# Two adapted layers in one kernel: tiles at multiples of 128 bytes, separate second blocks of the first row tiles, and another order of two loads

## The diff under test

- All tiles in SBUF begin at multiples of 128 bytes (before: 32, from a base at 64); the pitch of an `e_hl` half goes from 1168 to 1184 elements, and the column blocks from 400, 400, 360 to 416, 416, 328. The extended tiles begin 896 bytes ahead of `x_raw`.
- The second 128 columns of the first two W0 row tiles get loads and splits of their own, so that 768 columns remain for the last load instead of 896. The third k tile is also split in three pieces. In SyncE's queue the second k tile goes ahead of both remainders, and the remainder of the second row tile goes behind the third k tile.
- In each layer's first pass, form 5 of the ring is loaded ahead of the stack's rows, and form 6 ahead of B22's tokens.
- Some semaphores are merged (`d_bias`, `d_adapt`).

```diff
-OBW = -(-EXT // (16 * NOB)) * 16
+OBW = -(-EXT // (32 * NOB)) * 32
-E_PITCH = -(-EXT // 16) * 16
+E_PITCH = -(-EXT // 32) * 32
...
-        base = -(-nc.sbuf_base // 64) * 64
+        base = -(-nc.sbuf_base // 128) * 128
...
-                at[0] += -(-size // 32) * 32
+                at[0] += -(-size // 128) * 128
...
+        e_at = at[0]
+        at[0] += 7 * P
         x_at = at[0]
...
-            eng.dma_start(w0_raw[:, 0, 1, 0:P], w0[l, k_of(0), :, 0:P]).then_inc(S["d_w0h"], 16)
-            eng.dma_start(w0_raw[:, 1, 1, 0:P], w0[l, k_of(1), :, 0:P]).then_inc(S["d_w1h"], 16)
+            first, second = slice(0, P), slice(P, 2 * P)
+            eng.dma_start(w0_raw[:, 0, 1, first], w0[l, k_of(0), :, first]).then_inc(S["d_w0h"], 16)
+            eng.dma_start(w0_raw[:, 1, 1, first], w0[l, k_of(1), :, first]).then_inc(S["d_w1h"], 16)
+            eng.dma_start(w0_raw[:, 0, 1, second], w0[l, k_of(0), :, second]).then_inc(S["d_w0i"], 16)
+            eng.dma_start(w0_raw[:, 1, 1, second], w0[l, k_of(1), :, second]).then_inc(S["d_w1i"], 16)
...
-                sp.dma_start(w0_raw[:, 0, 1, P:D], w0[l, k_of(0), :, P:D]).then_inc(d_w0[0], 16)
                 pieces(1)
-                sp.dma_start(w0_raw[:, 1, 1, P:D], w0[l, k_of(1), :, P:D]).then_inc(d_w0[1], 16)
+                sp.dma_start(w0_raw[:, 0, 1, 2 * P:D], w0[l, k_of(0), :, 2 * P:D]).then_inc(d_w0[0], 16)
                 if l:
 
                     sp.wait_ge(S["pe_m"], done_at(g, W3, KH - 1))
-                for k in (4, 5, 6):
-                    load_e(l, k)
+                load_e(l, 4)
+                sp.dma_start(w0_raw[:, 1, 1, 2 * P:D], w0[l, k_of(1), :, 2 * P:D]).then_inc(d_w0[1], 16)
+                load_e(l, 5)
+                load_e(l, 6)
...
                 load_x(l, 0, B12)
+                load_ring(l, 0, 5)
                 first_stack(l)
                 sp.dma_start(bw_dram[l], bw_st[2 * LOW:P, :, :].bitcast(f32)).then_inc(S["d_bw"], 16)
-                load_ring(l, 0, 5)
+                load_ring(l, 0, 6)
                 load_x(l, 0, B22)
-                load_ring(l, 0, 6)
...
                     if i == 0:
-                        pe.wait_ge(S["w0h_lo"], 2 * l + r + 1)
+                        pe.wait_ge(S["w0h_lo"], 4 * l + r + 1)
                         if l:
                             pe.wait_ge(S["out_done"], 16 * (SUPER * l - 1) + (14, 16)[r])
                     elif i == 1:
+                        pe.wait_ge(S["w0h_lo"], 4 * l + 2 + r + 1)
+                    elif i == 2:
                         pe.wait_ge(S["w0_lo"], RT * l + r + 1)
                     elif r == 0:
-                        pe.wait_ge(S["e_lo"], (KT - 2) * l + i - 1)
+                        pe.wait_ge(S["e_lo"], (KT - 3) * l + i - 2)
                     for ob in range(NOB):
-                        if i < 2 and r == 0:
-                            pe.wait_ge(S["ep_lo"], 2 * NOB * l + i * NOB + ob + 1)
+                        if i < 3 and r == 0:
+                            pe.wait_ge(S["ep_lo"], 3 * NOB * l + i * NOB + ob + 1)
...
                 piece(0, 1)
                 piece(0, 2)
-                start(1)
+                start(1, 0)
+                start(0, 1)
+                start(1, 1)
+                for ob in range(NOB):
+                    piece(1, ob)
                 rest_of(0)
                 for ob in range(NOB):
-                    piece(1, ob)
+                    piece(2, ob)
                 rest_of(1)
```

More of the change, by code:

```diff
@@ L97, in fused_layers @@
         sem_names = (
-            "d_ids d_const d_w0h d_w1h d_w0a d_w0b d_lb d_adapt_a d_b d_scale d_b0 d_b1 d_bw "
+            "d_ids d_const d_w0h d_w1h d_w0i d_w1i d_w0a d_w0b d_lb d_adapt d_b d_bias d_bw "
             "w0h_hi w0h_lo w0_hi w0_lo ep_hi ep_lo e_hi e_lo lb_hi lb_lo acc_zero acc_half acc_done acc_hi acc_lo "
@@ L151, in fused_layers @@
         E_TILE = 2 * E_PITCH * 4
-        assert x_at + KT * E_TILE <= w0_at
-        e_hl = place("e_hl", [P, KT, 2, E_PITCH], f32r, x_at)
-        e_raw = place("e_raw", [P, KT, 2, E_PITCH], f32, x_at)
+        assert e_at + KT * E_TILE <= w0_at
+        e_hl = place("e_hl", [P, KT, 2, E_PITCH], f32r, e_at)
+        e_raw = place("e_raw", [P, KT, 2, E_PITCH], f32, e_at)
         ring_at = at[0]
@@ L178, in fused_layers @@
         hg = place("hg", [P, CH], f32)
-        acc_hl = place("acc_hl", [P, 2, EXT], f32r, at[0] - 5 * CH * 4)
-        assert 2 * EXT <= 5 * CH
+        acc_hl = place("acc_hl", [P, 2, E_PITCH], f32r, at[0] - 5 * CH * 4)
+        assert 2 * E_PITCH <= 5 * CH
         gates = place("gates", [P, TT, ER], f32, at[0] - CH * 4)
@@ L225, in freed @@
         def freed(nbytes):
-            return (nbytes - 1) // E_TILE + 1
+            return (x_at - e_at + nbytes - 1) // E_TILE + 1
         def tokens_in(eng, g, block, k):
@@ L313, in load_bias @@
             def load_bias(l):
-                sp.dma_start(b0_sb[:], b0[l]).then_inc(S["d_b0"], 16)
+                sp.dma_start(b0_sb[:], b0[l]).then_inc(S["d_bias"], 16)
                 sp.wait_ge(S["acc_zero"], l + 1)
-                sp.dma_start(acc[0:1, :], b1[l]).then_inc(S["d_b1"], 16)
+                sp.dma_start(acc[0:1, :], b1[l]).then_inc(S["d_bias"], 16)
             def store_forms(l, pair, places):
@@ L692, in piece, with start @@
                     k, (o, n) = E_ORDER[i], OB[ob]
-                    act.wait_ge(d_ep[i * NOB + ob], 16 * (l + 1))
+                    if i < 2:
+                        act.wait_ge(d_ep[i * NOB + ob], 16 * (l + 1))
+                    else:
+                        act.wait_ge(d_e[k], 16 * (l + 1))
                     nc.scalar.copy(e_hl[:, k, 0, o:o + n], e_raw[:, k, 1, o:o + n]).then_inc(S["ep_hi"], 1)
-                def start(r):
-                    act.wait_ge(S[("d_w0h", "d_w1h")[r]], 16 * (l + 1))
-                    nc.scalar.copy(w0_hl[:, r, 0, 0:P], w0_raw[:, r, 1, 0:P]).then_inc(S["w0h_hi"], 1)
+                def start(r, i):
+                    cols = slice(i * P, (i + 1) * P)
+                    act.wait_ge(S[(("d_w0h", "d_w1h"), ("d_w0i", "d_w1i"))[i][r]], 16 * (l + 1))
+                    nc.scalar.copy(w0_hl[:, r, 0, cols], w0_raw[:, r, 1, cols]).then_inc(S["w0h_hi"], 1)
                 def rest_of(r):
                     act.wait_ge(d_w0[r], 16 * KH * l + 16)
-                    nc.scalar.copy(w0_hl[:, r, 0, P:D], w0_raw[:, r, 1, P:D]).then_inc(S["w0_hi"], 1)
+                    nc.scalar.copy(w0_hl[:, r, 0, 2 * P:D], w0_raw[:, r, 1, 2 * P:D]).then_inc(S["w0_hi"], 1)
                 if l:
                     piece(0, 0)
-                    start(0)
+                    start(0, 0)
                 else:
-                    start(0)
+                    start(0, 0)
                     piece(0, 0)
@@ L711, in first @@
                 piece(0, 2)
-                start(1)
+                start(1, 0)
[3 more added lines that the diff above has]
+                    piece(1, ob)
                 rest_of(0)
                 for ob in range(NOB):
-                    piece(1, ob)
+                    piece(2, ob)
                 rest_of(1)
             def rest(l):
-                for k in E_ORDER[2:]:
+                for k in E_ORDER[3:]:
                     e_split(l, k)
@@ L756, in acc_split @@
                     act.wait_ge(S["hg_lo"], NCH * l)
-                nc.scalar.copy(acc_hl[:, 0, :], acc[:]).then_inc(S["acc_hi"], 1)
+                nc.scalar.copy(acc_hl[:, 0, 0:EXT], acc[:]).then_inc(S["acc_hi"], 1)
             def s_split(l, c):
@@ L892, in _ @@
                     if r == 5:
-                        act.wait_ge(S["d_adapt_a"], 16 * BATCH * (l + 1))
+                        act.wait_ge(S["d_adapt"], 32 * BATCH * (l + 1))
                         if l:
@@ L962, in e_split @@
                 k = E_ORDER[i]
-                dve.wait_ge(S["e_hi"], (KT - 2) * l + i - 1)
+                dve.wait_ge(S["e_hi"], (KT - 3) * l + i - 2)
                 sub(e_hl[:, k, 1, 0:EXT], e_raw[:, k, 1, 0:EXT], e_hl[:, k, 0, 0:EXT].bitcast(f32)).then_inc(S["e_lo"], 1)
@@ L968, in piece, with start @@
                     k, (o, n) = E_ORDER[i], OB[ob]
-                    dve.wait_ge(S["ep_hi"], 2 * NOB * l + i * NOB + ob + 1)
+                    dve.wait_ge(S["ep_hi"], 3 * NOB * l + i * NOB + ob + 1)
                     sub(e_hl[:, k, 1, o:o + n], e_raw[:, k, 1, o:o + n],
                         e_hl[:, k, 0, o:o + n].bitcast(f32)).then_inc(S["ep_lo"], 1)
[L973 to L976, removed]
+                def start(r, i):
+                    cols = slice(i * P, (i + 1) * P)
+                    dve.wait_ge(S["w0h_hi"], 4 * l + 2 * i + r + 1)
+                    sub(w0_hl[:, r, 1, cols], w0_raw[:, r, 1, cols],
+                        w0_hl[:, r, 0, cols].bitcast(f32)).then_inc(S["w0h_lo"], 1)
                 def rest_of(r):
                     dve.wait_ge(S["w0_hi"], RT * l + r + 1)
-                    sub(w0_hl[:, r, 1, P:D], w0_raw[:, r, 1, P:D],
```

(30 more changed lines are left out.)

## What the kernel has to compute

```python
def layer(x, W0, b0, A, B, scale, ids, W1, b1, router, lora_A, lora_B):
    y = x @ W0.T + b0 + scale[ids] * ((x @ A[ids].T) @ B[ids].T)      # rank 16, one adapter per batch entry
    p = softmax(y @ router.T)                                        # 8 experts
    w = top-2 of p, normalised to sum 1, 0 for the others
    h = einsum('td,erd->ter', y, lora_A)                             # rank 16 per expert
    return x + y @ W1.T + b1 + 2 * einsum('ter,eor,te->to', h, lora_B, w)
x = layer(layer(x, ...layer 0...), ...layer 1...)
```

## Baseline

| | before |
|---|---|
| measured time, median (3 runs) | 691.2 us (690.6 to 692.16) |
| profiled execution | 691.28 us, span 689.5 us |
| TensorE matmul busy | 683.0 us (99%), 3309 matmuls |
| VectorE / ScalarE / GpSimd busy | 420.1 / 232.3 / 260.9 us |
| DMA | 147.24 MB, mean 214 GB/s |
| fold matmuls, line 473 (high high), 128x400 and 128x360 | x432, mean 339 ns |
| fold matmuls, line 475 (low high) | x432, mean 338 ns |
| granted TensorE clock | 1.0 |

### Profiler output for the unedited kernel

How to read it: one execution, slowest core, us unless ns; L and a number is a source line. 1 busy time by engine, 2 the same in 40 slices (tenths; PEclk the granted TensorE clock), 3 DMA queues, 4 the chain that set the end, 5 groups by cost and what they waited for, 6 DMA issues and landing times.

```text
span 689.5 us, 9200 instructions
## 1 busy us (share of the span) xinstructions
PE 683.0 (99%) x3309; PEld 601.3 (87%) x3309; DVE 420.1 (61%) x697; ACT 232.3 (34%) x421; POOL 260.9 (38%) x217
## 2 busy tenths in 40 slices
PE   8999999999999999999999999999999999999997
PEld 7999999888888888888899999998788888888886
DVE  6564668777845484762573753896788437738423
ACT  6344245645221043220514244266342302422200
POOL 2372023045583150394134322030738525105920
PEclk9999999999999999999999999999999999999999
DMA  8255757993769844447832745789836886535633
GB/s 329 75 156 181 262 179 227 392 384 121 239 206 348 287 121 155 124 149 250 308 134 78 248 154 178 244 292 367 317 122 214 297 325 193 177 128 156 196 107 122
DMA packets 73554, 147.24 MB, mean 214 GB/s; under 512 B 6884, under 2 KB 37732, under 8 KB 73382
## 3 DMA queue, kind: packets, MB, share of 16 engines
q1 hardware_dynamic: 69958, 138.13, 58.9%
q10 hardware_dynamic: 2016, 6.42, 2.9%
q0 software_dynamic: 1536, 2.10, 1.1%
HBM read 98.42 MB, written 47.33 MB: 211 GB/s over the span
## 4 chain that ended last, share of the span: by engine, by line
PE 92%; DMA 4%; SPq 2%; DVE 1%; issue 0%; ACT 0%
PE ps L473 28%; PE ps L474 28%; PE ps L475 28%; PE ps L548 4%; PE ps L601 2%; DMA a_hl<-form_scratch 2%; DMA form_scratch<-f_hl 1%; DMA e_raw<-in_ext 1%; DVE f_hl L951 1%; PE ps L583 0%; SPq L357 0%; SPq L277 0%; PE ps L573 0%; SPq L364 0%; PE ps L570 0%
## 5 line engine op out<-in xcount | busy, mean ns | idle before, releaser
L473 PE MATMUL ps<-x_hl,a_hl 128*128 128x512 f32 x448 | 176.1, 393 | 0.4 <-DMA a_hl<-form_scratch 0.4
L474 PE MATMUL ps<-x_hl,a_hl 128*128 128x512 f32 x448 | 174.7, 390 | 0.0
L475 PE MATMUL ps<-x_hl,a_hl 128*128 128x512 f32 x448 | 174.6, 390 | 0.0
L473 PE MATMUL ps<-e_hl,w_hl 128*128 128x400 f32 (+1 forms) x432 | 146.3, 339 | 0.9 <-DVE w_hl L951 0.4
L474 PE MATMUL ps<-e_hl,w_hl 128*128 128x400 f32 (+1 forms) x432 | 146.1, 338 | 0.0
L475 PE MATMUL ps<-e_hl,w_hl 128*128 128x400 f32 (+1 forms) x432 | 146.0, 338 | 0.0
L473 PEld LDWEIGHTS ps<-x_hl,a_hl 128*128 128x128 f32 x448 | 84.1, 188 | 18.2 <-issue 0.8
L475 PEld LDWEIGHTS ps<-x_hl,a_hl 128*128 128x128 f32 x448 | 84.1, 188 | 17.9
L474 PEld LDWEIGHTS ps<-x_hl,a_hl 128*128 128x128 f32 x448 | 84.2, 188 | 17.0
L473 PEld LDWEIGHTS ps<-e_hl,w_hl 128*128 128x128 f32 x432 | 81.4, 188 | 2.5 <-DVE w_hl L951 1.3
L474 PEld LDWEIGHTS ps<-e_hl,w_hl 128*128 128x128 f32 x432 | 81.2, 188 | 0.0
(11 more groups left out here) (119 smaller groups left out, 980.4 us busy)
## 6 DMA issues: line engine op xcount, KB each, us to landing
a_hl<-form_scratch SPq DMA_DIRECT2D x112, 512.0 KB, 4.7
form_scratch<-f_hl SPq DMA_DIRECT2D x56, 512.0 KB, 6.8
e_raw<-in_ext SPq DMA_DIRECT2D x12, 580.0 KB, 8.4
w_raw<-in_w ACTq DMA_DIRECT2D x12, 512.0 KB, 3.6
x_raw<-in_xT SPq DMA_DIRECT2D x6, 1024.0 KB, 7.0
x_raw<-x_scratch SPq DMA_DIRECT2D x6, 1024.0 KB, 7.1
x_scratch<-x_raw SPq DMA_DIRECT2D x16, 256.0 KB, 2.9
out_T<-x_raw SPq DMA_DIRECT2D x16, 256.0 KB, 3.0
```

The costliest lines, as they stand in the source:

```text
L473: nc.tensor.matmul(dst, w_hi, m_hi, start=start, stop=False, skip_group_check=again)
L474: nc.tensor.matmul(dst, w_hi, m_lo, start=False, stop=False, skip_group_check=again)
L475: return nc.tensor.matmul(dst, w_lo, m_hi, start=False, stop=stop, skip_group_check=again)
```

## A guess before measuring

TensorE, busy for 683.0 of 689.5 us, was taken to set the time. From 691.2 us, 1.3 for the start and 0.4 for the ring were subtracted, giving 689.5 us, range 688.3 to 690.9.

## Timing with the edit

Faster: a run takes 0.57% less time than it did.

The changed kernel takes 688.03 us (median of 7 runs, 687.26 to 689.9); the kernel before, run beside it, 692.16 us. The ratio is 0.9943 (95% interval 0.9929 to 0.9957): faster by 0.57%, outside the forecast range of 688.3 to 690.9 us, and more than twice the forecast gain of 1.7 us. The profiled execution took 688.13 us with a span of 686.4 us, 3.1 us under the span before.

The account below looks back on a forecast made before the run.

Parts of the forecast that it names:

- B22's tokens: Layer 1's first pass: first read at 487.31, to come about 1 us later, with several us of slack behind them.
- The placing: Alignment of tiles TensorE reads: low halves take 338 ns, high halves 339 ns today; no effect expected.
- The start: First loop's opening k tiles: of 1.52 us lost to waits before the third k tile, 1.3 us won.
- the competing small loads: Start: two more small loads compete with the first pieces; in the unfavourable case, first pieces delayed by 0.5 us.
- a thin slack: Start: the row tile's second remainder has only some 0.4 us of slack.
- The ring: Layer 1's ring: TensorE's 0.41 us wait for the seventh form, behind B22's tokens, goes; 0.4 us won.
- The widths: Column blocks 416, 416, 328 have the same 1160 columns and count as 400, 400, 360; no effect expected on the path.
- The feared 5 ns a matmul for the narrow ones: Unfavourable case: 432 matmuls of 328 columns cost 5 ns more than their columns say, 2.2 us.

## Afterwards

### Why the prediction was right and wrong

**What made the kernel faster.** Of the 3.1 us between the two spans, 1.8 came from the placing of the tiles, 0.7 from the order of the ring's and B22's loads, and 0.6 from the start. The main cause is the first. A 512-column matmul takes about 226.7 ns from start to start when the addresses of its stationary and moving tile differ by a multiple of 256 bytes, and about 233 ns when they differ by 64 or 128 bytes more. Rounding the tiles up to 128 bytes brought the routers' matmuls (`s_hl` on `x_hl`) and half of the adapters' (`stack0`) to distance 0, which gave 0.86 and 0.21 us. The experts' matmuls with `lb_hl` and those with `px_hl`, at distance 0 before and after, got 0.45 and 0.21 us quicker as well. For `px_hl` the starts show how: its first seven matmuls behind each routers' run took 230.4 ns before and 226.6 after, the rest 226.7 in both, so the slow pace of an off-distance run lasts on for some matmuls. For `lb_hl`, which followed `stack` matmuls at distances 192 and 224, the same is likely and was not tried apart. With the rounding alone, the kernel before went from a span of 689.5 to 687.9 us (ratio 0.9976); with the rounding alone undone, the changed kernel's routers' runs of 16 matmuls went back from 3.63 to 3.73 us and the kernel took 689.73 us (ratio to before 0.9973).

**The placing: "I expect nothing". This is the step that failed.** The prediction put the placing of the tiles at nothing, because the fold's matmuls take 338 ns with the low half of `e_hl` and 339 with the high half, which lie at different multiples of 64, and took that for all matmuls. What was missing measured some 1.8 us between the two traces, and 1.6 us of span when the rounding was made alone. Two things were wrong with the step. It asked whether one tile's own address counts, and what counts is the distance between two: with every tile moved 64 bytes off a multiple of 128 and all distances kept, the kernel stayed fast (688.87 us, ratio 0.9948), while with the moving operands alone 64 bytes off it took 697.92 us. And it looked where distance counts least. Sorted by distance, the 400-column fold matmuls of the kernel before step by 181.4, 181.5, 180.7 and 181.1 ns at 0, 64, 128 and 192, and the 416-column ones of the changed kernel by 187.6 at 0 and 189.4 at 128, against some 6 ns at 512 columns; why the narrower ones are spared is not known. (The halves are also mixed within each group: in the middle column block, which starts 1600 bytes in, it is the high half that lies at an odd multiple of 64.) The list of groups of the kernel before, line by line and form by form, already held the hint. The routers' matmuls with `s_hl` have 395 ns there, and the `px_hl` matmuls of the same width on the same `x_hl` have less:

```profile
L548 PE MATMUL ps<-x_hl,s_hl 128*128 128x512 f32 x128 | 31.2, 395 | 0.0
...
L473 PE MATMUL ps<-x_hl,px_hl 128*128 128x512 f32 x64 | 25.0, 391 | 0.0
...
L474 PE MATMUL ps<-x_hl,px_hl 128*128 128x512 f32 x64 | 24.9, 389 | 0.0
```

The Trainium skill, "SBUF — State Buffer", section "A bandwidth-pool intuition that's wrong (but worth ruling out)", gives TensorE a second, independent read port for weight loads. By that the two operands' addresses should not meddle with each other; the runs here disagree (226.7 against 232.8 ns for the `s_hl` matmuls with `s_hl` moved by 64 bytes), and the measurement decides.

**The start: 1.3 us forecast, 0.6 measured, the direction right.** The prediction took all but 0.2 us of the 1.52 us of waits ahead of the third k tile as won. The three waits between 9.5 and 14.2 us did go. The term missed a new wait: the first k tile's third block was read at 7.12 instead of 5.87 us, and TensorE stood until 8.17. The forecast had named the competing small loads, and the 0.2 us were to cover them and a thin slack. It also expected the third k tile ready near 11.7; VectorE began its first block only at 11.87 and its three blocks took 1.50 us, which by then cost nothing, since TensorE came to it at 13.47. And it called the first of the old waits, the one at 10.02, a wait on the split of the remaining 896 columns, where the row names `e_hl`: that block came late because VectorE was at that split from 8.29 to 9.38. The two rows of the kernel before:

```profile
5.87 0.49 ACT L694 CAST e_hl<-e_raw 128x360 fp32r<-128x360 f32 x1 [0.36 <-DMA e_raw<-in_ext]
...
8.29 1.09 DVE L951 TENSOR_TENSOR w_hl<-w_raw,w_hl 128x896 fp32r<-128x896 f32 x1 [1.16 <-ACT w_hl L702]
```

In the five other kernels with this start the third k tile began between 12.73 and 13.33 us (13.47 in the profiled execution of the change, 14.18 and 14.34 with the old start), so the start is worth 0.7 to 1.5 us, by when the first loads land. Whether the two added loads delay that block was not tried.

**The ring: 0.4 us forecast, 0.7 measured, the mechanism right.** The ring's seventh form, an operand of layer 1's first pass, stood in the queue behind B22's tokens. Loading it ahead of them removed the wait; this term was sized too small. It had been taken from the idle time in the timeline's brackets, 0.41 us. Idle time is counted from the modelled end of the matmul before; from start to start the matmuls stood 0.80 us apart instead of 0.23, and the next one 0.31, 0.65 us in all. B22's tokens were first read at 486.24 instead of 487.31, some 0.5 us late against a run that was by then 1.6 us ahead, and nothing waited for them, as forecast.

**The widths: no effect forecast, none found.** 416, 416 and 328 columns took as long as 400, 400 and 360: the stretch of layer 1's fold without waits took 109.06 us before (346.49 to 455.55) and 109.16 after. The feared 5 ns a matmul for the narrow ones did not come.

**What stays open.** The measured ratio means 3.0 to 4.9 us, and the two traces account for 3.1. The kernel before scatters more (690.6 to 694.2 us in those 7 runs), and its profiled execution, at 691.28 us, was one of its quicker ones; where its slower executions lose time was not seen. Why the distance counts, and why the pace stays slow behind an off pair, is open too: no run separates a mechanism.

### What to carry to other kernels

Where TensorE is the bound and its matmuls are like these (fp32r, 512 columns), place the stationary and the moving tile of a matmul at a distance of a multiple of 256 bytes, and the stationary tile of the next one too, and read the step from start to start of each kind of matmul apart: a kind that takes 233 ns where others of its width take 227 is a gain of up to 3% on that kind with nothing waiting. At the fold's 400 columns there was nothing to gain. When a tile is padded or moved, check the distances of all tiles behind it, since every pair across the edit changes. And size a wait on TensorE by the starts around it, not by the idle time: 0.41 us of idle cost 0.65.

### What the runs showed of the hardware that was not expected

- The distance rule above, for 512-column fp32r matmuls with 128 x 128 weights: 226.7 to 227.8 ns at distance 0 modulo 256 (`s_hl`, `px_hl`), 232.8 to 233.4 at 64 and 128. The cost at 32 and 160 was not measured, and why it is 256 is not known. The Trainium skill, "TensorE: Matmul & The Clock Gate", section "Wait — 56ns, not 53.3ns?", gives columns by 2.4 GHz and some 2.5 ns a matmul, 215.7 ns at 512 columns; the fp32r matmuls here do not agree, as none of the kinds came under 226 ns on average, even at the good distance.
- Inside the changed kernel the adapters' matmul with `stack0` (distance 0 from its `low_mv`) took 226.7 ns on average and the one with `stack1` (distance 128) 234.2, and the matmul just ahead of a `stack1` one some 6 ns more too, so a part of the gain is still to be had.
- The pace stays slow for some matmuls behind a pair at a distance of 64: 230.4 ns over the first seven `px_hl` matmuls behind a run with `s_hl` in the kernel before, 226.7 after them, at distance 0 all the while. The `lb_hl` matmuls, at distance 0 in six kernels, took 227.1 to 227.2 ns in three of them and 229.2 to 229.5 in the other three, which have a pair at 64 or 192 shortly ahead; that the one explains the other was not tried.
